# Weight casts one unit sooner, and the reciprocal of a batch's sums in two halves beside two units

### Which function is being tuned?

```python
qh = (q @ Wq + bq)        # 16 heads of 8; keys and values from the context
scores = einsum('bhqd,bhkd->bhqk', qh, kh) / sqrt(8)
attn = softmax(scores, axis=-1)
x = x + (einsum('bhqk,bhkd->bhqd', attn, vh) as rows) @ Wo + bo   # q = layernorm(x)
y = layernorm(x).reshape(-1, 128)
for wg, wu, wd in experts:            # 8 experts, 128 -> 512 -> 128
    acc = acc + (silu(y @ wg) * (y @ wu)) @ wd
x = x + acc
```

### Which lines change?

The casts of an expert's weights come in units 0, 1 and 2 of the expert before it, where they came in units 1, 2 and 3; during the first expert they stay in 1, 2 and 3. The low half of the first expert's down weights is made on GpSimd in two instructions, with a slot of the hidden tile for the product, where VectorE made it in one. The three small factors are made in unit 5, where they were made in unit 1. The reciprocal of a batch's sums, one instruction of 256 columns in step 15, becomes two of 128 columns, in steps 15 and 16, and the product with it comes in step 16.

```diff
+        def next_weights(k):
+            e, u = k // FT, k % FT
+            m = u - 1 if e == 0 else u
+            return (m, e + 1) if e + 1 < E and 0 <= m < 3 else None
...
@@ GpSimd, before the chunks
+            pool.wait_ge(s_ws, 1)
+            pool.tensor_scalar(h32[:, 3, :], w32[:, 2, 0, :], wscale[:, 2:3], None, ALU.mult).then_inc(s_wds, 1)
+            pool.wait_ge(s_wds, 1)
+            pool.wait_ge(s_wh, 3)
+            pool.tensor_tensor(w16[:, 5, 0, :], h32[:, 3, :], w16[:, 2, 0, :], ALU.subtract).then_inc(s_wdl, 1)
...
@@ ScalarE, each unit
                     if i == 4:
                         values_copy(CB, 2 * CB, 3)
+                    if i == 8:
                         act.wait_ge(s_fac, 1)
-                    if c == 0 and u > 0 and e + 1 < E:
-                        weight_high(u - 1, e + 1)
+                    if c == 0 and next_weights(k) is not None:
+                        weight_high(*next_weights(k))
...
@@ VectorE
+            def sums_inverse(b, t):
+                dve.wait_ge(s_o_ps, b + 1)
+                nc.vector.reciprocal(r_sum[:, P * t:P * t + P], ps[:, O_BANK[b], LQ + P * t:LQ + P * t + P]).then_inc(s_rs, 1)
             def norm_out(b):
-                dve.wait_ge(s_o_ps, b + 1)
-                nc.vector.reciprocal(r_sum[:, :], ps[:, O_BANK[b], LQ:2 * LQ]).then_inc(s_rs, 1)
-                dve.wait_ge(s_rs, b + 1)
+                dve.wait_ge(s_rs, CB + T * (b - CB) + T)
                 nc.vector.tensor_tensor(oT[:, :], ps[:, O_BANK[b], 0:LQ], r_sum[:, :], ALU.mult).then_inc(s_o, 1)
...
+                if i == 3:
+                    dve.wait_ge(s_wdl, 1)
...
                 if s == 15:
+                    sums_inverse(b, 0)
+                if s == 16:
+                    sums_inverse(b, 1)
                     norm_out(b)
...
-                    if i == 1:
-                        weight_low(2, 0)
+                    if i == 5:
                         factors()
-                    if c == 0 and u > 0 and e + 1 < E:
-                        weight_low(u - 1, e + 1)
+                    if c == 0 and next_weights(k) is not None:
+                        weight_low(*next_weights(k))
...
@@ TensorE, before the product with a low half
-                if first:
-                    pe.wait_ge(s_wl0 if first == UNIT else s_wl, 3 * e + m + 1)
+                if first and m == 2 and e == 0:
+                    pe.wait_ge(s_wdl, 1)
+                elif first:
+                    pe.wait_ge(s_wl0 if first == UNIT else s_wl, 3 * e + m + (e == 0))
```

More of the change, by code:

```diff
@@ L235, in build @@
         s_wh, s_wl, s_wh0, s_wl0 = sem("weights_hi"), sem("weights_lo"), sem("first_unit_weights_hi"), sem("first_unit_weights_lo")
+        s_wds, s_wdl = sem("first_down_weights_scaled"), sem("first_down_weights_lo")
         s_st2, s_mv2, s_ve2, s_rstd2, s_sh2, s_xn2 = sem("ln2_stats"), sem("ln2_mean_var"), sem("ln2_var_eps"), sem("ln2_rstd"), sem("ln2_shift"), sem("ln2_rows")
```

### What did one profiled run look like?

The page is one execution under the profiler, slowest core; times in us unless marked ns, Lnnn a source line. Parts: engine busy times, 40 slices in busy tenths (PEclk is TensorE's granted clock), DMA queues, the critical chain, the costliest instruction groups (busy, mean ns, idle before and its releaser), DMA issues.

```text
span 331.3 us, 5459 instructions
## 1 busy us (share of the span) xinstructions
PE 318.5 (96%) x1836; PEld 165.4 (50%) x1836; DVE 223.3 (67%) x398; ACT 237.8 (72%) x437; POOL 199.9 (60%) x225
## 2 busy tenths in 40 slices
PE   7899989999999999999999999999999999999995
PEld 6668434544534445544544445444554444444464
DVE  5987899879969556667677787867574444433434
ACT  4986977999778565897676755887766666566674
POOL 6557378768446755756555855444566655665563
PEclk9999999999999999999999999999999999999999
DMA  5993100000001100000001000000000000000000
GB/s 158 341 354 88 28 20 2 0 0 2 2 7 27 28 2 32 0 3 1 7 19 36 2 1 32 3 0 0 3 0 3 0 0 34 0 0 0 4 0 32
DMA packets 14880, 10.51 MB, mean 32 GB/s; under 512 B 3842, under 2 KB 12804, under 8 KB 14852
## 3 DMA queue, kind: packets, MB, share of 16 engines
q1 hardware_dynamic: 14274, 10.16, 10.2%
q10 hardware_dynamic: 578, 0.00, 0.1%
HBM read 7.74 MB, written 1.05 MB: 27 GB/s over the span
## 4 chain that ended last, share of the span: by engine, by line
PE 71%; DVE 10%; ACT 7%; issue 5%; POOL 3%; SPq 3%; DMA 1%; POOLq 0%; DVEq 0%; ACTq 0%
PE ps L1220 20%; PE ps L1217 19%; PE ps L1214 19%; PE ps L1089 3%; DVE w L803 2%; PE ps L1050 2%; PE ps L1064 2%; POOL hl L431 2%; SPq L297 1%; ACT hh L618 1%; DVE gated L924 1%; DVE h L928 1%; DVE nmax L745 1%; PE ps L1096 1%; ACT q_op L517 1%
## 5 line engine op out<-in xcount | busy, mean ns | idle before, releaser
L431 POOL TENSOR_TENSOR hl<-h,hh 128x512 f16<-128x512 f32 (+1 forms) x131 | 148.9, 1139 | 113.9 <-ACT hh L618 113.5
L921 DVE SCALAR_TENSOR_TENSOR h<-ps,fac,sg 128x512 f32<-128x512 f32 (+1 forms) x81 | 58.5, 722 | 64.2 <-ACT sg L609 63.3
L1217 PE MATMUL ps<-xh,w 128*128 128x512 f16 (+1 forms) x264 | 98.4, 373 | 2.8 <-DVE w L803 2.8
L1214 PE MATMUL ps<-xh,w 128*128 128x512 f16 (+1 forms) x264 | 98.4, 373 | 0.6 <-DVE gated L924 0.5
L1220 PE MATMUL ps<-xl,w 128*128 128x512 f16 (+1 forms) x264 | 98.4, 373 | 0.0
L618 ACT CAST hh<-h 128x512 f16<-128x512 f32 (+1 forms) x132 | 78.9, 598 | 4.8 <-DVE h L928 2.4
L609 ACT ACTIVATE sg<-ps,fac 128x512 f32<-128x512 f32 (+1 forms) x81 | 53.8, 664 | 39.6 <-PE ps L1220 38.6
L1220 PE MATMUL ps<-hl,w 128*128 128x512 f16 (+1 forms) x132 | 49.2, 373 | 1.0 <-POOL hl L431 1.0
L1214 PE MATMUL ps<-hh,w 128*128 128x512 f16 (+1 forms) x132 | 49.2, 373 | 0.0
L1217 PE MATMUL ps<-hh,w 128*128 128x512 f16 (+1 forms) x132 | 49.1, 372 | 0.0
L924 DVE SCALAR_TENSOR_TENSOR gated<-sg,ps 128x512 f32<-128x512 f32 x51 | 34.9, 684 | 20.5 <-ACT sg L611 19.6
(11 more groups left out here) (166 smaller groups left out, 325.5 us busy)
## 6 DMA issues: line engine op xcount, KB each, us to landing
w<-in_L_ffn_Wd SPq DMA_DIRECT2D x4, 512.0 KB, 9.7
w<-in_L_ffn_Wg SPq DMA_DIRECT2D x4, 512.0 KB, 7.9
w<-in_L_ffn_Wu SPq DMA_DIRECT2D x4, 512.0 KB, 8.4
x_sb<-in_x SPq DMA_DIRECT2D x3, 256.0 KB, 8.4
q_op<-q_hi SPq DMA_DIRECT2D x24, 32.0 KB, 1.9
out_rows<-y_sb SPq DMA_DIRECT2D x3, 256.0 KB, 2.1
q_op<-q_lo SPq DMA_DIRECT2D x12, 32.0 KB, 1.9
k_op<-k_rows SPq DMA_DIRECT2D x24, 8.0 KB
```

The source lines that it names most:

```text
L431: pool.tensor_tensor(hl[i % 4][:, cols], h32[:, i % 4, cols], hh[i % 4][:, cols], ALU.subtract).then_inc(s_hl, 1)
L921: nc.vector.scalar_tensor_tensor(out=h32[:, i % 4, cols], in0=ps[:, 2 + u % 2, cols], scalar=fac[:, 1:2], in1=sg[i % 2][:, cols], op0=ALU. ...
L1214: nc.tensor.matmul(dst, w16[:, m, e, cols], hi, start=start, stop=False)
L1217: nc.tensor.matmul(dst, w16[:, 3 + m, e, cols], hi, start=False, stop=False)
```

### How long did it take before?

| | |
|---|---|
| median of three runs | 333.25 us (333.14 to 333.48) |
| the profiled execution's own time | 333.08 us |
| its span | 331.3 us |
| busy: TensorE (PE) | 318.5 us, 96% |
| busy: VectorE (DVE) | 223.3 us, 67% |
| busy: ScalarE (ACT) | 237.8 us, 72% |
| busy: GpSimd (POOL) | 199.9 us, 60% |
| L921, hidden values with Silu, DVE | x81, mean 722 ns |
| L803, low half of a weight, DVE | x22, mean 1049 ns |
| granted TensorE clock, mean | 0.999 |

### What was predicted before the run?

The prediction took TensorE to bound the kernel where the change acts. It summed -2.7 us of removed waits and +5.0 us of projection waits to +2.3 us, so 335.6 us, range 333.6 to 337.6.

### What happened to the run time?

Slower: a run takes 1.7% more time than it did.

The changed kernel took 339.21 us (median of 6 runs, 338.45 to 340.25) against 333.25 us (333.14 to 335.06): a ratio of 1.0169, with a 95% interval of 1.0148 to 1.0191. It is slower, the way that was forecast, but by 5.96 us where 2.35 were forecast, and above the range. Three of the six executions, at a mean granted TensorE clock of 1.000, took 338.45 to 338.92 us, the other three, at 0.993 to 0.995, took 339.49 to 340.25 us, and the median lies between the two groups.

A forecast was written before the change was run, and what follows sets the result against it.

The forecast's parts named there:

- TensorE bounds the stage, and a wait of its own adds nearly its whole length: Expert stage: TensorE, busy 318.5 of 331.3 us, runs units back to back; work taken off VectorE alone brings nothing.
- a delay of 0.8 to 1.3 us at each of the four projections beside a unit with tanh: Output projections of four of six batches: waiting for the later product, counted as 4 x 1.1 us.
- the case that the forecast worked out: One batch's projection: gate's tanh ends at 155.59, product now about 158.3 or 158.8, projection's product before at 157.51.
- the bounds of 1.3 and 0.8 us: Projection's wait: 0.8 us for product end at 158.3, 1.3 us at 158.8 if the first hidden step starts at 156.04.
- the 1.93 us of one batch: Before the change, the product ended at 155.58, 1.93 us before the projection's product at 157.51.
- the term of 0.3 us: Projections of two batches meeting a Silu unit: its single VectorE step of 0.72 us leaves about 0.3 us wait each.
- the gain of 2.7 us from the casts: TensorE's waits: 2.2 of 2.8 us for weight casts and 0.5 us for the gated product go, -2.7 us.
- the two terms: Whole kernel: -2.7 us from vanished cast and gated-product waits, +5.0 us from projection waits, together +2.3 us.
- the 5.0 forecast: Six output projections waiting for the later product: 4 x 1.1 + 2 x 0.3 = +5.0 us.

### Why the direction held and the size was missed

**The cause of the loss is the place of the second half of the reciprocal and of the product.** They stand behind the hidden work of the next unit, which itself waits for that unit's gate; the output projection stands in TensorE's program before they are done, and TensorE takes its work in order. With the halves and the product moved back into one step, and everything else of the change kept, the kernel took 333.16 us; with the halves alone, and the casts as before, 338.58 us; before the change it took 333.47 us in the same comparison. And with the halves left where the change put them, but the projection and all that hangs on it up to the rows' transposition one step later, it took 332.31 us (333.29 us before the change, in that comparison): what costs is not the later product but that a consumer's step was not moved with it. Moving only a part of that chain moved the wait (5.5 us at the transposition in place of 6.0 us at the projections) and left the time at 338.50 us.

**Right in the second and third chunks, not in the first: TensorE bounds the stage, and a wait of its own adds nearly its whole length.** VectorE's busy time did not change (223.3 to 223.0 us), while TensorE gained 6.0 us of waits at the projections. In the second and third chunks four projections account for 4.6 us and the loss was 4.65 us. In the first chunk it did not hold, as told below.

**Right in the mechanism, and near in size partly by luck: a delay of 0.8 to 1.3 us at each of the four projections beside a unit with tanh.** The forecast reckoned from the moment at which the projection would have started, which is 0.22 us behind the start of the matmul before it. Reckoned so, the four delays were 1.31, 1.39, 1.26 and 1.04 us (recorded as waits of 1.16, 1.23, 1.10 and 0.88 us). The second and the fourth are the case that the forecast worked out, where the product had ended 1.9 us ahead of the projection. In the second, VectorE's step began 0.46 us behind its gate, in the fourth 0.10 us behind it; the bounds of 1.3 and 0.8 us stood for just these two cases. The others come near by luck: the forecast took the 1.93 us of one batch for all, but before the change the product had ended 1.1 us ahead in the third and only 0.14 us ahead in the first:

```profile
85.45 0.42 DVE L773 TENSOR_TENSOR r_sum<-ps,r_sum 128x256 f32<-128x256 f32 x1
...
86.01 0.62 PE L1096 MATMUL ps<-wo_sb,r_sum 128*128 128x128 f32 x4
```

**Mis-sized: the term of 0.3 us for each of the two batches beside a unit with Silu.** One was delayed by 0.51 us (a recorded wait of 0.35), the other, in the first chunk, by 1.45 us (1.29). The term took only the Silu unit's single hidden step into account, and again the 1.93 us of another batch: in the first chunk's batch the product had ended 0.34 us ahead of the projection. And VectorE had other work between the halves there, as the timeline of the changed kernel shows:

```profile
100.66 0.95 DVE L785 RECIPROCAL r_sum<-ps 128x128 f32<-128x128 f32 x1
101.52 0.65 DVE L750 SCALAR_TENSOR_TENSOR q_lo<-ps,bq_s,q_hi 128x512 f16<-128x512 f32 x1
102.09 0.74 DVE L819 SCALAR_TENSOR_TENSOR w<-w,wscale 128x512 f16<-128x512 f32 x1
102.75 0.75 DVE L939 SCALAR_TENSOR_TENSOR h<-ps,fac,sg 128x512 f32<-128x512 f32 x1
103.41 0.41 DVE L809 SCALAR_TENSOR_TENSOR xl<-ps,xh 128x256 f16<-128x256 f32 x1
103.74 0.95 DVE L785 RECIPROCAL r_sum<-ps 128x128 f32<-128x128 f32 x1
```

A query cast (0.65 us), a weight cast (0.74 us) and a cast of the rows (0.41 us) stand there beside the hidden step.

**A wait costs more than its record.** Over the 4.65 us lost between units 48 and 92, the four waits sum to 3.56 us, so each cost about 0.27 us more than its record. In the second chunk's first batch the projection follows its predecessor by 1.61 us (158.46 to 160.07), where 0.22 us was the normal step before the change (157.29 to 157.51, the second of these the projection's):

```profile
157.29 0.38 PE L1220 MATMUL ps<-xl,w 128*128 128x512 f16 x1
```

The projection took 0.71 us in place of 0.61. That makes 1.39 + 0.10 us = 1.49 us lost against 1.23 us recorded: a matmul is drawn 0.38 us long while the next starts 0.22 us behind it, and idle time counts from the drawn end. That the further 0.10 us is the load of the late operand, which no longer hides behind running matmuls, is argued and not shown. The Trainium skill, on its page "Trainium Kernel Development and Optimization", section "Performance Expectations", calls TensorE's matmul busy time a bad metric for how close a kernel is to roofline, because matmuls are pipelined. This trace agrees as to the pipelining, and shows that the drawn ends mislead for idle time too.

**Failed: the gain of 2.7 us from the casts.** The waits for casts and for the gated product did vanish (3.3 us in the trace of before), but with the casts alone the kernel took 333.73 us, 1.0001 of before (0.9982 to 1.0019). The step took a removed wait for a gain without asking what ends the next one. In the first units TensorE came sooner to the first scores of the attention, and there the transfer of the query operands was the limit: the scores started at 45.07 us with the old casts and with the new ones, and the wait grew from 0.46 to 1.84 us. With 1.2 us of smaller waits that came up behind it, TensorE's waits in the first chunk fell only from 5.0 to 4.2 us. Further, in the profiled execution of that run TensorE then ran at half clock for some units, which made it busy for 1.3 us more. The clock alone does not explain the missing gain: at a mean granted clock of 0.997 or more the casts alone took 332.79 to 333.26 us (four executions) against 333.07 to 333.67 us before (14), on the mean 0.3 us less. When the attention was put one unit later, the wait for the transfers went away and 2.0 us of waits on row maxima and 1.2 us on an exponential came in its place; the time was 332.76 us against 333.29 us before, with an interval (0.9973 to 1.0003) that just includes no change. So the first chunk has several chains of nearly equal length; what each of them alone would give stays open.

**Failed too: that the two terms add.** With 0.10 us each for the longer projections, the six cost 7.6 us in the trace of the changed kernel, reckoned from when they could have started, 2.6 us more than the 5.0 forecast. The two in the first chunk make 3.0 us of this, but that chunk took only 0.7 us more than before. With the halves alone, and the casts as before, it was much the same: 3.5 us at two projections and 0.9 us more for the chunk, since TensorE came later to its other waits there. The three waits for casts ahead of the first late projection stayed as they were (1.3 us in all); of the three waits behind it, two for casts of 0.77 us each and one of 0.52 us for the gated product, 0.28 us was left. So a good part of what the sooner casts were to win goes with the late projections alone, and the forecast took it off once more. That the 5.0 us forecast for the projections agrees with the 5.1 us that the halves alone cost (338.58 less 333.47) is so in part luck: 7.7 us at the projections, less what the first chunk took back.

Together: without the gain of the casts the forecast would have been 338.25 us, so that term is the larger error. On top of the halves the casts brought nothing: at a mean granted clock of 0.997 or more the whole change took 338.45 to 338.92 us and the halves alone 338.38 to 338.75 us, three executions each. The rest of the measured 5.96 us goes with the lower clock, at which half of the changed kernel's executions ran; where in them it fell, no trace shows.

### What carries over to other kernels?

When work is moved to a later step in one engine's program, look for every consumer down the chain that keeps its step in another engine's program: the lateness is paid at the first that is not moved with it, here once per batch. Read the slack as the producer's end against the consumer's start, in every place where the pair stands (0.14 to 1.93 us here, where the forecast took 1.93 for all), and set against it all that the producing engine has queued in between, not only the moved work. And count a removed wait as a gain only if the next thing that engine needs is also there sooner, and if another part of the same change does not hide that wait anyway.

### What did the runs show of the hardware?

The reciprocal cost 0.948 us for 128 columns and 1.748 us for 256, while a product of 256 columns took 0.42 us; two halves in a row took 1.76 us together, so on VectorE the cutting cost next to nothing.

TensorE's granted clock fell to 0.50, the lower of its two levels (1.2 of 2.4 GHz), in the profiled execution with the casts alone, soon after the first scores at 45.07 us. From 43 to 45 us TensorE had been busy for 0.23 of 2 us (1.16 of 2 us in the kernel before, where the clock stayed at 1.00). Matmuls of 512 columns started 0.43 us apart where they had started 0.22 us apart, and the third scores, begun at 49.39 us before, began at 51.07 us, although the first had started at the same 45.07 us. The same fall, behind a wait of 1.8 to 1.9 us for the same transfers, stands in the traces of three more runs: with the halves in one step, with the projection one step later, and with its whole chain one step later. The profiled execution of the whole change waited 1.86 us at the same place and kept its clock. The mean clock of an execution goes with its time: with the casts alone, runs at 0.994 to 0.995 took 333.7 to 334.5 us and those at 0.998 to 1.000 took 332.8 to 333.3 us. The kernel before has both kinds too: five of 19 executions, at 0.993 to 0.995, took 334.85 to 335.07 us, the others 333.07 to 333.67 us. The Trainium skill, page "TensorE: Matmul & The Clock Gate", section "Wait — 56ns, not 53.3ns?", gives 426.7 and 215.7 ns from start to start of such matmuls at the two levels, and this trace agrees (0.43 and 0.22 us).

SyncE needed 5.25 us to issue eight transfers of 32 KB and 2.51 us for four, 0.63 to 0.66 us each, and each landed 1.9 us behind its issue: in this chain of twelve the issuing was the larger part. The Trainium skill, page "Trainium Kernel Development and Optimization", section "Key Constraints", says that issuing from several engines at once saves just this sequencer time; no run here tried it.
